# Values matmuls of an attention key step issued in two halves at two places, and the shift-row DMAs issued by SyncE

**Profiler page.** The page is one execution under the profiler, slowest core; times in us unless marked ns, Lnnn a source line. Parts: engine busy times, 40 slices in busy tenths (PEclk is TensorE's granted clock), DMA queues, the critical chain, the costliest instruction groups (busy, mean ns, idle before and its releaser), DMA issues. The chain is left out here.

```text
span 1680.1 us, 32797 instructions
## 1 busy us (share of the span) xinstructions
PE 1473.2 (88%) x9207; PEld 457.1 (27%) x9207; DVE 1306.9 (78%) x2850; ACT 1282.3 (76%) x1606; POOL 333.5 (20%) x445
## 2 busy tenths in 40 slices
PE   6787888888889899898889888988898899998888
PEld 3444212222222222222222222222222222222217
DVE  6897798888878788887788787878887888878606
ACT  3233238998888888887888788888888888888885
POOL 5565207300111001100110011001110011001505
PEclk9898659999999999999999999999999999999999
DMA  6333400311112112211221122112121122010206
GB/s 214 111 120 104 127 1 2 87 42 35 34 41 54 22 38 54 54 38 39 54 54 38 40 54 54 39 40 46 39 52 19 32 54 54 26 32 23 86 1 201
DMA packets 67616, 94.65 MB, mean 56 GB/s; under 512 B 17989, under 2 KB 52437, under 8 KB 67170
## 3 DMA queue, kind: packets, MB, share of 16 engines
q1 hardware_dynamic: 49408, 58.62, 13.2%
q0 software_dynamic: 10512, 29.44, 6.5%
q10 hardware_dynamic: 7506, 4.28, 0.9%
HBM read 67.74 MB, written 24.15 MB: 55 GB/s over the span
## 5 line engine op out<-in xcount | busy, mean ns | idle before, releaser
L1109 ACT ACTIVATE probs<-st_ps 128x1024 f32<-128x1024 f32 x1024 | 999.1, 1027 | 59.6 <-PE st_ps L1348 59.0
L1138 DVE TENSOR_REDUCE chunk_max<-wide_ps 128x1 f32<-128x512 f32 x1276 | 821.5, 685 | 176.7 <-PE wide_ps L1335 165.6
L1348 PE MATMUL st_ps<-q_st,k_st 51*128 51x512 f16 x2048 | 668.9, 388 | 1.4 <-ACT probs L1109 0.2
L1362 PE MATMUL o_ps<-probs,vh 128*32 128x512 f32 x4096 | 550.8, 610 | 0.7 <-ACT probs L1109 0.7
L1335 PE MATMUL wide_ps<-k_st,q_st 48*128 48x512 f16 x1276 | 425.0, 392 | 51.8 <-DVE chunk_max L1138 33.0
L1335 PE MATMUL wide_ps<-f_st,q_st 48*128 48x512 f16 x768 | 306.2, 400 | 97.7 <-ACT apart_abs L1078 72.4
L1078 ACT ACTIVATE apart_abs<-wide_ps 128x512 f32<-128x512 f32 x384 | 230.3, 600 | 184.9 <-PE wide_ps L1335 155.8
L1144 DVE CUSTOM_DVE_ANT_0 fold_sum<-wide_ps,apart_abs 128x512 bf16<-128x512 f32 x384 | 262.5, 684 | 28.4 <-PE wide_ps L1335 25.6
L1016 POOL COPY vh<-v_sb 128x256 f32 (+1 forms) x32 | 12.5, 396 | 983.4 <-ACT o_acc L1095 980.2
L1335 PEld LDWEIGHTS wide_ps<-k_st,q_st 48*128 48x128 f16 x1276 | 110.4, 94 | 324.8 <-DVE chunk_max L1138 153.9
L1335 PEld LDWEIGHTS wide_ps<-f_st,q_st 48*128 48x128 f16 x768 | 71.4, 93 | 455.6 <-DVE chunk_max L1138 205.7
(11 more groups left out here) (146 smaller groups left out, 931.1 us busy)
## 6 DMA issues: line engine op xcount, KB each, us to landing
q_st<-qk_parts SPq DMA_DIRECT2D x192, 64.0 KB
k_st<-qk_parts SPq DMA_DIRECT2D x192, 64.0 KB
qk_parts<-parts SPq DMA_DIRECT2D x16, 512.0 KB, 2.9
ffn_sorted<-y_tile SPq DMA_DIRECT2D x40, 128.0 KB, 3.9
xn<-xn_sb SPq DMA_DIRECT2D x8, 512.0 KB, 3.7
xc_sb<-in_L_attn_x_dram SPq DMA_DIRECT2D x32, 128.0 KB, 2.7
out_dram<-y_sb SPq DMA_DIRECT2D x32, 128.0 KB, 2.4
x_sb<-in_L_attn_x_dram ACTq DMA_DIRECT2D x6, 512.0 KB, 3.6
```

Of the source, the lines that this page charges most:

```text
L1109: nc.scalar.activation(probs[kt % P_BUFS][:, half * (L // 2):(half + 1) * (L // 2)], st_ps[half][:], ACT.Exp, scale=scale).then_inc(exp_do ...
L1138: nc.vector.tensor_reduce(maxima[:, qt, j:j + 1], wide_ps[k % WIDE][:], AX_X, ALU.max).then_inc(wide_read, 1)
L1348: mm = nc.tensor.matmul(st_ps[half][:, c * 512:(c + 1) * 512], k_st[u][HALF:HALF + RA, kt * P:(kt + 1) * P], q_st[u][HALF:HALF + RA, j * 5 ...
L1362: last = nc.tensor.matmul(o_ps[VW * c:VW * (c + 1), :], vh[u][:, kt, :], probs[kt % P_BUFS][:, c * 512:(c + 1) * 512], start=(kt == 0), st ...
```

**Starting point.**

| | us |
|---|---|
| time, median of 3 | 1681.56 (1679.91 to 1681.67) |
| profiled execution, its own time | 1681.86 |
| its span | 1680.1 |
| PE busy | 1473.2 (88%) |
| DVE busy | 1306.9 (78%) |
| ACT busy | 1282.3 (76%) |
| POOL busy | 333.5 (20%) |

**Reference program.**

```python
xn = _layernorm(x, axis=-1)                    # x: (2, 2048, 256), f32
x = x + attn(xn) + ffn(xn)
# attn: 16 heads of 16 channels, RoPE on q and k
w = softmax(einsum('bhqd,bhkd->bhqk', q, k * scale))
o = einsum('bhqk,bhkd->bhqd', w, v)
return o_all_heads @ w_out + b_out
# ffn: every token goes to one of 8 experts
idx = argmax(einsum('bsd,td->bst', x, sign(tile_sigs)))
out = (x @ W[idx] + b[idx])
```

**Modification.** The values of a key step are issued as two halves of two matmuls, each behind its own exponential. In key step kt, the second half of step kt-2 stands ahead of the first score matmul, and the first half of step kt-1 ahead of the third. The three DMAs of the shift rows of a slot, which ScalarE issued behind the exponentials of key step 13, are issued by SyncE, but for those of the first slot.

```diff
@@ block.sync @@
+            def load_shift(slot, u):
+                sp.wait_ge(shift_read, slot + 1)
+                for a in range(SHIFTS):
+                    sp.dma_start(q_st[u][HALF + RS + a:HALF + RS + a + 1, :].rearrange("a (t q) -> a t q", q=P),
+                                 shift_rows[a * KT:(a + 1) * KT, :]).then_inc(shift_in, 16)
+
             def load_body(b, j, stores):
                 for u in range(HEAD_BUFS):
                     load_slot(b, j * HEAD_BUFS + u, j * HEAD_BUFS + (b * H + u), u)
                     if stores is not None:
                         for c in range(sum(FFN_TILES[:u]), sum(FFN_TILES[:u + 1])):
                             store_ffn(stores, c)
+                    load_shift(j * HEAD_BUFS + (b * H + u - 2), (u - 2) % HEAD_BUFS)
...
             sp.dma_start(id_dram.rearrange("(p n) a -> p (n a)", p=P), no_ids[:]).then_inc(ids_zero_out, 16)
+            load_shift(1, 1)
             sp.wait_ge(ids_out, 16 * TILES)
...
+            for n in range(SLOTS - 2, SLOTS):
+                load_shift(n, n % HEAD_BUFS)
@@ block.scalar @@
-                    if kt == TURN_AT + 1 and not known(slot, SLOTS - 1):
-                        load_shift(slot + 1, (u + 1) % HEAD_BUFS)
@@ block.tensor @@
-            def values(slot, u, kt):
+            def values(slot, u, kt, half):
-                if kt == 0:
+                if kt == half == 0:
                     if not known(slot, 0):
                         pe.wait_ge(o_read, slot)
                     pe.wait_ge(vh_done, slot + 1)
-                pe.wait_ge(exp_done, slot * 2 * KT + 2 * kt + 2)
-                for c in range(QC):
+                pe.wait_ge(exp_done, slot * 2 * KT + 2 * kt + half + 1)
+                for c in range(2 * half, 2 * half + 2):
                     last = nc.tensor.matmul(o_ps[VW * c:VW * (c + 1), :], vh[u][:, kt, :], probs[kt % P_BUFS][:, c * 512:(c + 1) * 512],
                                             start=(kt == 0), stop=(kt == KT - 1), tile_position=(0, VW * c))
-                last.then_inc(pv_mm, 1)
+                if half:
+                    last.then_inc(pv_mm, 1)
+
+            def values_behind(slot, u, kt, half):
+                if kt >= 0:
+                    values(slot, u, kt, half)
+                elif not known(slot, 0):
+                    values(slot - 1, (u - 1) % HEAD_BUFS, KT + kt, half)
...
                     for j in range(QC):
+                        if j == 0:
+                            values_behind(slot, u, kt - 2, 1)
+                        if j == 2:
+                            values_behind(slot, u, kt - 1, 0)
                         if searched(slot, kt):
                             bank_free(pe, slot, i, u, k)
                             search(k, n, qt, j, uses[k])
                             k += 1
                         scores(slot, u, kt, j)
-                    if kt:
-                        values(slot, u, kt - 1)
-                    elif not known(slot, 0):
-                        values(slot - 1, (u - 1) % HEAD_BUFS, KT - 1)
```

More of the change, by code:

```diff
@@ L1065, in _, with load_first_shift @@
         def _(act):
-            def load_shift(slot, u):
-                act.wait_ge(shift_read, slot + 1)
+            def load_first_shift():
+                act.wait_ge(shift_read, 1)
                 for a in range(SHIFTS):
-                    act.dma_start(q_st[u][HALF + RS + a:HALF + RS + a + 1, :].rearrange("a (t q) -> a t q", q=P),
+                    act.dma_start(q_st[0][HALF + RS + a:HALF + RS + a + 1, :].rearrange("a (t q) -> a t q", q=P),
                                   shift_rows[a * KT:(a + 1) * KT, :]).then_inc(shift_in, 16)
@@ L1125, in _ @@
                 if qt == KT:
-                    load_shift(0, 0)
+                    load_first_shift()
                     k += 1
@@ L1460, in _ @@
             bodies(pe, slot_work)
-            values(SLOTS - 1, HEAD_BUFS - 1, KT - 1)
+            values(SLOTS - 1, HEAD_BUFS - 1, KT - 2, 1)
+            values(SLOTS - 1, HEAD_BUFS - 1, KT - 1, 0)
+            values(SLOTS - 1, HEAD_BUFS - 1, KT - 1, 1)
             pe.wait_ge(wide_read, base(SLOTS, BODIES, 0, BY_DVE))
```

**Effect.** Slower: a run takes 16.9% more time than it did.

| | before | after |
|---|---|---|
| median, us | 1681.62 | 1964.86 (1963.73 to 1966.94) |
| ratio to before, 95% interval | | 1.1687 [1.1667, 1.1707] |
| profiled span, us | 1680.1 | 1962.7 |
| PE busy, us | 1473.2 | 1881.9 |
| DVE busy, us | 1306.9 | 1346.2 |

The change costs 283 us. The time lies inside the range that was given, near its upper end (1970), 60 us above the 1905 us forecast.

What follows compares the result with a forecast made beforehand. TensorE was to become the limit: 512 key steps of 2.8 to 3.06 us (1434 to 1567 us) plus 100 us, against 1390 us, adds 144 to 277 us. Forecast 1905 us, between 1825 and 1970; slower 0.94.

Steps and rivals of the forecast that it cites:

- TensorE needed less than its busy share said: Stage B before the change: a key step needs 1.97 us of TensorE out of 2.71 us; the rest is waiting.
- feed-forward matmuls and transposes: Other TensorE work beside the key steps after the change: estimated to add 100 us.
- Two groups take as long as four: Values matmuls on TensorE: two column groups take as long as four, so the change doubles the values' array time.
- The size of a place: Array time of each half of the values: 0.95 to 1.09 us, giving a key step of 2.8 to 3.06 us.
- The lower bound: Low end of the array time claimed for each half of the values: 0.95 us, giving a 2.8 us key step.
- Waits nearly vanish: Key steps after: about 2.3 us of TensorE work between a score matmul and its PSUM tile's next use nearly removes waits.
- The other way to the end: Rival: two column groups finish in half the time of four, array time stays 1.97 us; about 1650 us, faster 0.04.
- The DMAs lie off the new path: Shift-row DMAs moved to SyncE: ScalarE is freed of 31 x 3 issues, which lie off the new path.

**Why the prediction was right, and low by 60 us.**

**The main cause.** Before the change the four matmuls of the values, each on 32 columns of the array of its own, ran side by side and held TensorE for 1.00 us. The change puts two of them at one place and two at another, with full-width score matmuls between. Each pair takes 0.98 us, about what all four took, and the array time of the values doubles. Three runs show it: with the same halves issued back to back the kernel took 1715.41 us instead of 1964.86; with only one matmul left at nearly every place it still took 1960.82 us; and with the values changed as in the diff, but the DMAs left on ScalarE, it took 1966.76 us.

**TensorE needed less than its busy share said: right.** TensorE was put at 1.97 us of array time in a step of 2.71 us, although it was shown as 88% busy. Counted from start to start in the timeline, 512 x 1.97 us of key steps and 84 us of feed-forward matmuls and transposes make 1093 us of about 1390 us, so 297 us were free. After the change 512 x 3.04 + 84 = 1640 us were needed and the stretch lasted 1674 us. The need rose by 547 us, some 264 us of it went into what had been waiting, and the rest is the 283 us of the result. Whoever had taken 88% for the true load would have expected about 400 us more.

**Two groups take as long as four: right.** It was read from two numbers: eight narrow instructions of 0.6 us within 1.06 us, and 0.49 us for one f32 instruction of full width. The 0.49 us was the busy time of a group, with the modelled ends in it, from a stage where the granted clock was 0.86 in the mean, and so came out too long. In a stretch at full clock of the kernel before, four such instructions start within 1.71 us, 0.43 us each:

```profile
62.58 1.88 PE L724 MATMUL qk_ps<-xt_sb,wqk_sb 128*128 128x512 f32 x4
64.29 1.05 PE L737 MATMUL v_ps<-wvs_sb,xt_sb 128*128 128x264 f32 x4
```

A pass of the values is 0.45 us, so the comparison holds. The chapter "TensorE: Matmul & The Clock Gate" of the Trainium skill (Part 3, Measured speedup vs the span model) gives the span of packed matmuls as the length of one plus about 4 ns for each further tile. The runs agree: as medians over the places, 0.978, 0.985 and 0.998 us for one, two and four groups, which is 3 to 4 ns for each further group in each of the two passes.

**The size of a place: the term that missed.** A place was given 0.95 to 1.09 us, hence 2.8 to 3.06 us a step, and the forecast of 1905 us took a value near the middle. The measured place is 1.08 us. The timeline of PE after takes it apart (window 1004.07:1004.30, then 1004.72:1005.00, which shows the second pass alone):

```profile
1004.07 0.62 PE L1371 MATMUL o_ps<-probs,vh 128*32 128x512 f32 x2
1004.52 0.60 PE L1371 MATMUL o_ps<-probs,vh 128*32 128x512 f32 x2
```

The first pass holds the array for 0.45 us, the second for 0.53 us until the next pair starts at 1005.05, 0.08 us more. The pair ahead takes 0.31 instead of 0.22 us, 0.09 us more. So a place is 2 x 0.45 us for the passes and about 0.17 us for going over to the values and back. The timeline before had the sum already, 1.00 us from the start of the values to the next pair and 0.09 us more in the pair ahead. The lower bound had no row behind it. With 1.08 us the same sum gives 512 x 3.04 + 100 = 1657 us of key steps, 267 us more than before, and 1949 us in all. The 16 us that are left are the net of smaller terms: TensorE stood still for 38 us, which the sum had put at nothing, the feed-forward matmuls and transposes took 84 us where it had 100, and 1021 half steps were counted where it had 1024. "TensorEngine Tiling (Array Packing)" of the Trainium skill (Key Properties) says that a change of the tiling mode drains TensorE. The 0.09 us ahead of the values and the 0.08 us behind them agree with it; no run changes the mode alone, so that the switch is their cause is not shown.

**Waits nearly vanish: right.** TensorE stood still for 38 us in 1674, where it had been free for 297 in 1390. The other way to the end, about 1650 us, needed two column groups to finish in half the time of four. They took 0.98 us against 1.00 us, so it had no room.

**The DMAs lie off the new path: right.** With the DMAs moved and with the DMAs left on ScalarE the kernel takes the same time (ratios 1.1687 and 1.1697). Before the change they were on the path. Moving them alone made the kernel faster, 1656.38 us, a ratio of 0.9855 [0.9836, 0.9874], because three issues of about 0.6 us held back ScalarE's next instruction once a slot, by 0.72 us in the mean. So the diff joins a gain of 1.5% and a loss of 17%, and the loss moves the limit to TensorE, where the gain can't be seen.

**What to carry to other kernels.**

Matmuls that are narrow in columns are cheap only as a set: count places, not matmuls. Whoever splits such a set to start a part earlier pays the whole price again at each new place; parts of different steps can be put together at one place instead, which here gave back 249 of the 283 us. Before adding work to an engine that the page shows as nearly full, or trusting one that it shows as free, take its need from start to start in the timeline, the change-overs included. And time the parts of a change alone: the DMAs moved by themselves were worth 1.5%.

**What the runs showed of the hardware that was not expected.**

The issues of three small DMAs (510 to 619 ns each) held ScalarE back by 0.72 us a slot even though they were issued beside a running exponential of 1.03 us; the sum of the issues, 1.8 us, outlasts it. The profile puts this idle time down to TensorE. Going over from the score matmuls to the values and back holds TensorE for about 0.17 us at each place. Leaving out nearly half of the values' matmuls (1920 of 4096 instructions) saved 4 us of 1965, within the noise: a column group that runs beside another adds about 7 ns to a place.
